# Inverse transform with the spectrum as the moving operand, variance from the spectrum, and x1 stored with columns on partitions

**Profile.** How to read it: one execution, slowest core, us unless ns; L and a number is a source line. 1 busy time by engine, 2 the same in 40 slices (tenths; PEclk the granted TensorE clock), 3 DMA queues, 4 the chain that set the end, 5 groups by cost and what they waited for, 6 DMA issues and landing times.

```text
span 952.3 us, 12674 instructions
## 1 busy us (share of the span) xinstructions
PE 928.2 (97%) x4272; PEld 767.5 (81%) x4272; DVE 666.7 (70%) x1028; ACT 413.3 (43%) x695; POOL 245.5 (26%) x201
## 2 busy tenths in 40 slices
PE   6999999999999999999999999999999999999995
PEld 6988888888888888888888788887787877877874
DVE  7978898889787632856376732247777688697796
ACT  5543424343255434324433442244436645545545
POOL 1200000000012107300820082008833333343434
PEclk9999999999999999999999999999999999999998
DMA  7112221303238512433243367320203003002002
GB/s 268 46 54 102 110 88 68 121 31 132 110 145 305 191 35 88 177 128 127 77 176 133 146 224 261 132 89 23 67 1 133 1 0 134 0 0 88 1 1 88
DMA packets 34316, 97.65 MB, mean 103 GB/s; under 512 B 3552, under 2 KB 5728, under 8 KB 33376
## 3 DMA queue, kind: packets, MB, share of 16 engines
q1 hardware_dynamic: 20160, 51.49, 15.0%
q10 hardware_dynamic: 9504, 28.84, 8.6%
q0 software_dynamic: 4608, 16.78, 5.0%
HBM read 64.59 MB, written 32.51 MB: 102 GB/s over the span
## 4 chain that ended last, share of the span: by engine, by line
PE 89%; DVE 4%; issue 3%; POOL 2%; ACT 2%; DMA 1%; SPq 0%; DVEq 0%; ACTq 0%; POOLq 0%
PE ps L1506 25%; PE ps L1507 24%; PE ps L1508 24%; PE ps L1662 8%; PE ps L1663 7%; POOL wrk L557 1%; PE ps L1603 1%; DVE praw L1377 1%; DMA ev<-wT_d 1%; POOL arena L646 0%; DVE arena L1066 0%; DVE wrk L1387 0%; DVE ev L1459 0%; DVE arena L1073 0%; POOL act_h L642 0%
## 5 line engine op out<-in xcount | busy, mean ns | idle before, releaser
L1506 PE MATMUL ps<-rhs,arena 128*128 128x512 f32 x576 | 224.6, 390 | 1.5 <-DVE rhs L1335 1.2
L1507 PE MATMUL ps<-rhs,arena 128*128 128x512 f32 x576 | 224.4, 390 | 0.0
L1508 PE MATMUL ps<-rhs,arena 128*128 128x512 f32 x576 | 224.1, 389 | 0.0
L1377 DVE SCALAR_TENSOR_TENSOR praw<-ps,gus,praw 128x512 f32<-128x512 f32 x264 | 183.2, 745 | 58.1 <-PE ps L1663 57.8
L1151 DVE TENSOR_TENSOR hid<-act_h,hid 128x512 fp32r<-128x512 f32 x64 | 54.9, 857 | 157.7 <-ACT hid L775 157.7
L1662 PE MATMUL ps<-rhs,arena 128*128 128x512 f32 x352 | 139.1, 395 | 1.7 <-DVE rhs L1341 1.1
L1663 PE MATMUL ps<-rhs,arena 128*128 128x512 f32 x352 | 137.2, 390 | 0.0
L1506 PEld LDWEIGHTS ps<-rhs,arena 128*128 128x128 f32 x576 | 108.2, 188 | 24.8 <-issue 2.5
L1508 PEld LDWEIGHTS ps<-rhs,arena 128*128 128x128 f32 x576 | 108.1, 188 | 22.8
L1507 PEld LDWEIGHTS ps<-rhs,arena 128*128 128x128 f32 x576 | 108.2, 188 | 21.9
L731 ACT ACTIVATE ev<-ps 128x512 f32<-128x512 f32 x96 | 56.7, 596 | 112.8 <-PE ps L1508 99.0
(11 more groups left out here) (178 smaller groups left out, 1403.6 us busy)
## 6 DMA issues: line engine op xcount, KB each, us to landing
praw<-w_d POOLq DMA_DIRECT2D x18, 512.0 KB, 3.8
wrk<-w_d POOLq DMA_DIRECT2D x14, 512.0 KB, 4.8
gu_d<-gu_out ACTq DMA_DIRECT2D x11, 512.0 KB, 2.8
dn_d<-dn_out ACTq DMA_DIRECT2D x11, 512.0 KB, 2.8
arena<-gu_d ACTq DMA_DIRECT2D x11, 512.0 KB, 4.1
arena<-dn_d ACTq DMA_DIRECT2D x11, 512.0 KB, 4.5
stage<-xT_d SPq DMA_DIRECT2D x4, 1024.0 KB, 4.7
spill_t<-wrk SPq DMA_DIRECT2D x8, 512.0 KB, 3.1
```

The costliest lines, as they stand in the source:

```text
L1377: stt(acc(j, i), ps[:, bank[first][name, j, g]], gus[:, 2 * j + i, g:g + 1], acc(j, i), ALU.mult, ALU.add).then_inc(dve_c, VC.step(f"{name ...
L1506: nc.tensor.matmul(o, w_h, x_h, start=first, stop=False)
L1507: nc.tensor.matmul(o, w_h, x_l, start=False, stop=False)
L1508: return nc.tensor.matmul(o, w_l, x_h, start=False, stop=last)
```

**Starting point.**

| what | value |
| --- | --- |
| time, median of 3 (range) | 954.27 us (954.27 to 954.55) |
| the profiled execution, its span | 954.23 us, 952.3 us |
| TensorE busy | 928.2 us, 97% of the span, 4272 matmuls |
| VectorE, ScalarE, GpSimd busy | 666.7, 413.3, 245.5 us |
| 456 to 540 us (a tile of stage B with decoding of FP4 weights): TensorE, VectorE busy | 84.0, 51.9 us of 84 |
| 632 to 722 us (mostly the first tile of stage C) | 87.3, 65.1 us of 90 |
| 722 to 797 us (second tile of stage C) | 74.6, 60.2 us of 75 |
| 797 to 871 us (third tile of stage C) | 73.7, 59.1 us of 74 |
| granted TensorE clock | 1.00 up to 871 us, 0.96 after |

**Reference program.**

```python
x_hat = fft(x)
attn  = cumsum(conj(fft(x@Wq)) * fft(x@Wk) * fft(x@Wv), axis=-2)
x_hat = x_hat + attn
t_args = conj(fft(x@Ws)) * x_hat
h = relu(concat(t_args.real, t_args.imag) @ W1 + b1) @ W2 + b2     # W1 1024x2048, W2 2048x1024
x_hat = x_hat + fft(x@Wt) * complex(h) - fft(x@Ws) * t_args         # the spectrum z
x1 = layernorm(x + real(ifft(x_hat)))                               # no weights
gate, up = split(x1 @ w_gu.T)                                       # 2 x 1408, FP4 weights
y  = (silu(gate) * up) @ w_down.T
out = layernorm(x1 + y / sqrt(mean(y*y) + 1e-6))
```

**Patch.** The inverse transform takes the table as the stationary operand (128 of its columns suffice, by symmetry) and z as the moving one, 512 wide. Its result has columns on partitions, in an order that the host undoes. The variance of a row is computed from the power of the spectrum, summed over partitions by a matmul with ones; the mean is left out by zeroing one entry of the table. Normalizing is a multiplication by a reciprocal of 128x512. x1 is stored as it is (x1t), and is loaded straight as the operand of stage C. For the residual a second copy is made: VectorE transposes 32x32 blocks in place, the copy is stored (x1b), and 16 DMAs a tile gather it in pieces of 32 floats. The last tile's work moves partly into the second tile of stage C. The PE transposes go, and the order of the steps at the tile boundaries of stage C is changed.

```diff
-PE_EXTRA = {10 + s: [f"ifft{s}"] for s in range(KT)}
+PE_EXTRA = {9: ["re"], 10: ["im"], 11: ["power"]}
+ACT_EXTRA = {3: ["zhi0"], 5: ["sq0"], 7: ["zhi1"], 9: ["sq1"], 10: ["re1", "phi"], 11: ["im1"], 12: ["vcp", "std"]}
+DVE_EXTRA = {4: ["zlo0"], 8: ["zlo1"], 9: ["pow_r", "pow_i", "pow"], 10: ["s0", "s1", "plo"],
+             11: ["d0", "d1", "minus", "plus"], 12: ["rstd"], 13: ["norm0", "norm1"], 14: ["turn0", "turn1", "turn2", "turn3"]}
...
+PE_C = {0: {8: ["re"], 9: ["im"]}, 1: {0: ["power"]}}
+DVE_C_LATE = {0: {5: ["zlo0"], 7: ["zlo1"], 8: ["pow_r", "pow_i", "pow"], 9: ["plo"]}, 1: {1: ["rstd"], 3: ["turn0", "turn1"], 4: ["turn2", "turn3"]}}
+DVE_C_BETWEEN = {1: {(0, 1): ["minus"], (0, 2): ["plus"], (2, 1): ["norm0"], (2, 2): ["norm1"]}}
...
-            def ifft(t, s, last=False):
-                for p in range(2):
-                    for c in range(2):
-                        z = [zz[:, l, m, s * P:(s + 1) * P] for l in range(2)]
-                        mm = product(o[:, p * HALF:(p + 1) * HALF], z, f, c == 0, c == 1)
+            def inverse(t, name, in_ffn=False):
+                for i in range(2):
+                    elif i == 0 and name == "im":
+                        pe.wait_ge(dve_b, VB.at(t, "s1"))
+                    m = 2 * i + (name == "im")
+                    mm = product(own_bank(name, i, in_ffn), f, z, True, True)
+            def total_power(t, in_ffn=False):
+                one = all_ones[:, 0:1].to_broadcast([P, P])
+                nc.tensor.matmul(o, one, arena[:, SLOT_POWER, 0], start=True, stop=False)
+                nc.tensor.matmul(o, one, arena[:, SLOT_POWER, 1], start=False, stop=True
-            def transpose(k, to, sem_pe, steps):
-                for s in range(KT):
-                    mm = nc.tensor.transpose(ps[:, to, s * P:(s + 1) * P], stage[:, s, k * P:(k + 1) * P], ident[:, :])
...
+            def unfold(t, name, in_ffn):
+                if name in ("s0", "s1", "d0", "d1"):
+                    tt(to, own_bank(part, 0, in_ffn), other, ALU.subtract if name[1] == "1" else ALU.add)
+                elif name == "minus":
+                    tt(wrk[:, 0:2], wrk[:, 2:4], wrk[:, 4:6], ALU.subtract)
+                else:
+                    tt(wrk[:, 2:4], wrk[:, 2:4], wrk[:, 4:6], ALU.add)
+            def normalize(t, name):
+                if name == "rstd":
+                    nc.vector.reciprocal(std_bc, std_bc)
+                else:
+                    tt(wrk[:, i:i + 2], wrk[:, i:i + 2], std_bc..to_broadcast([P, 2, TT]), ALU.mult)
+            def turned(t, name):
+                dve.wait_ge(st_x1t, stored(t))
+                nc.vector.transpose(wrk[:, i], wrk[:, i])
...
+            def rows(to, t, done):
+                sp.wait_ge(st_x1b, stored(t + 1))
+                for s in range(KT):
+                    src = x1b_d[t, :, :, s * P:(s + 1) * P].rearrange("k (a c) (b r) -> b c (k a) r", c=32, r=32)
+                    for b in range(P // 32):
+                        sp.dma_start(to[32 * b:32 * b + 32, s].rearrange("c (g r) -> c g r", r=32), src[b])
...
             def t_out(t, ms):
-                    if m >= 2:
-                        act.wait_ge(st_x1[m - 2], stored(t - 1))
+                    act.wait_ge(st_x1b, stored(t - 1))
```

More of the change, by code:

```diff
@@ L38 @@
 N_BW = 2 * NH
[L39 removed]
+SLOT_IDFT, SLOT_POWER = 32, 33
 NSLOT = 34
@@ L206, in c_names @@
             to += [f"gate{j}_{g}", f"up{j}_{g}"]
-            dve += ["rstd", "norm0", "norm1"] if (j, g) == (NI - 1, 1) else []
+            if j == NI - 1 and g:
+                dve += [f"rlo{k}" for k in ((g - 1,) if g < KT - 1 else (KT - 2, KT - 1))]
+            if j == 0 and g >= 1:
+                dve += ["rstd", "norm0"] if g == 1 else [f"norm{g - 1}"]
+            if j == 1 and g == 1:
+                dve += ["norm3"]
         if j >= 2:
@@ L225, in c_names, with block_step, c_ring @@
             act.append("std")
[L226 to L229, removed]
     return pe, act, dve, pool
-def c_ring(first):
+def block_step(kind, t, j):
+    return (t + 1, f"{kind}P") if j == NI - 1 else (t, f"{kind}{j}")
+def c_ring(t):
     order = []
@@ L238, in c_ring, with build @@
             order += [("gate", j, g), ("up", j, g)]
-        if first and j in IFFT_AFTER:
-            order += [("ifft", s) for s in IFFT_AFTER[j]]
+        for name in PE_C.get(t, {}).get(j, []):
+            order += [(name, i) for i in range(BANKS.get(name, 1))]
     return order
-def build(nc, xT, wT, dft, idft, w12, gu_words, dn_words, gu_scales, cst, shl, ident_d, out):
+def build(nc, xT, wT, dft, idft, w12, gu_words, dn_words, gu_scales, cst, shl, out):
     ctx = ExitStack()
@@ L306, in build @@
         st_t, st_u, st_g = sem("st_t"), sem("st_u"), sem("st_g")
-        st_x1 = [sem(f"st_x1_{i}") for i in range(KT)]
-        st_out = sem("st_out")
+        st_x1b = sem("st_x1b")
+        st_x1t, st_out = sem("st_x1t"), sem("st_out")
         w_sum, w_dif, w_hi = sem("w_sum"), sem("w_dif"), sem("w_hi")
@@ L359, in evs, with acc, hid_c, own_bank @@
             return ev[:, a_slot(sig, p, c) % NBANK]
[L362 to L366, removed]
+        def acc(t, j, i):
+            return praw[:, i, (t * NI + j) % 2]
+        def hid_c(t, j):
+            return arena[:, hid_slot(t * NI + j)]
         y_c = ev[:, 0:KT]
[L370 to L378, removed]
+        last_h = acc(NT - 1, NI - 2, 0)
+        residual_c = hid[:, :, :, :].rearrange("q a b n -> q (a b) n").bitcast(F32)
+        std_bc, other = wrk[:, 4], wrk[:, 1]
+        def own_bank(name, i, in_ffn):
+            return ps[:, bank[PE_C_TILE[name]][name, i] if in_ffn else 6 + (i if name in BANKS else 1)]
         def gu_raw(i):
@@ L423, in _ @@
         def _(sp):
-            for q in (st_t, st_u, st_g, *st_x1):
+            for q in (st_t, st_u, st_g, st_x1t, st_x1b):
                 sp.sem_inc(q, 16)
@@ L537, in _ @@
[L537 to L543, removed]
+            load_x1t(1)
+            sp.wait_ge(pe_b, PB.at(NT - 1, f"w2_{NH - 1}"))
+            rows(residual_c, 0, ld_res)
+            sp.wait_ge(dve_c, VC.at(0, "rlo3"))
+            load_x1t(2)
+            store_x1(NT - 1)
@@ new lines, in _ @@
+            for t in range(2, NT):
+                sp.wait_ge(dve_c, VC.at(t - 1, "z3"))
+                rows(residual_c, t - 1, ld_res)
+                sp.wait_ge(dve_c, VC.at(t - 1, "rlo3"))
+                if t + 1 < NT:
+                    sp.wait_ge(st_x1t, stored(NT))
+                    load_x1t(t + 1)
+                else:
+                    rows(stage, t, ld_last)
+                for s in range(KT):
+                    sp.wait_ge(dve_c, VC.at(t, f"norm{s}"))
+                    sp.dma_start(out_v[t - 2, s], wrk[:, s]).then_inc(st_out, 16)
@@ L639, in gated, with ffn @@
             def gated(t, j, between=()):
-                pool.wait_ge(act_c, AC.at(t, f"silu{j}"))
+                tile, name = block_step("silu", t, j)
+                pool.wait_ge(act_c, AC.at(tile, name))
                 pool.wait_ge(dve_c, VC.at(t, f"up{j}_3"))
-                tt(act_h[:, :], act_h[:, :], acc(j, 1), ALU.mult).then_inc(pool_c, GC.step(f"mul{j}"))
+                tt(act_h[:, :], act_h[:, :], acc(t, j, 1), ALU.mult).then_inc(pool_c, GC.step(block_step("mul", t, j)[1]))
                 spectra(NT, between)
[L644 to L648, removed]
+                tile, name = block_step("hi", t, j)
+                pool.wait_ge(act_c, AC.at(tile, name))
+                h = hid_c(t, j)
+                tt(h[:, 1], act_h[:, :], h[:, 0].bitcast(F32), ALU.subtract).then_inc(pool_c, GC.step(block_step("lo", t, j)[1]))
+            def ffn(t, beside):
                 for j in range(NI):
@@ L655, in ffn @@
                             steps = steps[1:]
+                    elif t:
+                        gated(t - 1, NI - 1)
                     spectra(NT, steps)
[L657 to L663, removed]
+            for t in range(NT):
+                ffn(t, {} if t else POOL_C)
             pool.wait_ge(rows_rstd, 1)
@@ L792, in std_b, with squares @@
[L792 to L797, removed]
-                for n in names:
-                    if n[:3] == "odd":
-                        odd(t, int(n[3:]), last)
+            def squares(t, p):
+                act.wait_ge(dve_b, VB.at(t, f"zlo{p}"))
+                nc.scalar.activation(wrk[:, 2 * p:2 * p + 2], wrk[:, 2 * p:2 * p + 2], ACT.Square
+                                     ).then_inc(act_b, AB.step(f"sq{p}"))
@@ new lines, in extra @@
+            def extra(t, names, in_ffn=False):
+                for n in names:
+                    if n[:3] == "zhi":
+                        zhi(t, int(n[3:]))
+                    elif n[:2] == "sq":
+                        squares(t, int(n[2:]))
+                    elif n == "phi":
+                        power_hi(t)
+                    elif n in ("re1", "im1"):
+                        other_half(t, n[:2], in_ffn)
+                    elif n == "vcp":
```

(220 more changed lines are left out.)

413 lines of the change are left out of this document (166 added, 247 removed).

**Outcome.** About level: a run takes 0.45% more time than it did.

The changed kernel took 958.56 us (median of 5, 957.75 to 959.15) against 954.27 us: a ratio of 1.0045, 95% interval 1.003 to 1.006. The forecast was 940 us, range 932 to 951: the time lies above the range, and the change, which was to gain 1.5%, lost 0.4%.

A forecast was written before the change was run, and what follows sets the result against it. The prediction took TensorE, busy 97% of the span, to bound the kernel where the change acts. It summed 954 - 22 + 3 + 3 + 3, and 1 for the reciprocal, to about 942, leaned to 940 us, range 932 to 951.

The forecast's parts named there:

- the 21 us of gain: TensorE's queue over four tiles: shorter matmuls and removed PE transposes together save about 21 us.
- allowed 10: Delays given back across stages B and C: 3 + 3 + 3 us, and 1 for the reciprocal.
- 10 us for shorter matmuls: Inverse on TensorE: 14 matmuls 512 wide replace four groups of twelve 256-wide a tile, saving about 10 us over four tiles.
- 10.6 us for the transposes: TensorE: PE transposes removed, 2.64 us a tile, 10.6 us over four tiles.
- The step that failed: Stage B: the inverse's second half waits for sums made after a hidden split, about 1 us in each of three tiles.
- read as slack: Stage B: VectorE has long waits for ScalarE before its hidden splits, 95.4 us, though its queue is in order.
- 1.5 us in each of two tiles with decoding: Stage B, steps 11 to 14: VectorE's new work beside the decoding pushes the last splits back, 1.5 us in each of two tiles.
- up to 1 us a tile for the reciprocal: Wide reciprocal on VectorE: if it takes several ordinary operations' time, each of four tiles loses up to 1 us more.
- the 7 that were counted: VectorE: about eleven more 512-wide operations and a 128x512 reciprocal, some 7 us a tile.
- Three us were allowed in its second tile: Stage C's second tile: VectorE busy 60 of 75 us and a four-bank ring, so extra operations may cost 3 us.
- the tile boundaries at 1 us of gain: Stage C: tidier tile boundaries may add 1 us to the saving.
- The way to the other side: Tile boundaries: turns and next outputs wait for stores, TensorE waits 8 us each, about 960 us; slower had chance 0.09.

**Why the forecast was wrong.**

**The main cause.** The change takes about 21 us out of TensorE's queue and puts two of its new products, the second half of the inverse and the power product, where they must wait in every one of three stage B tiles. With only these two products moved one MLP step later, the kernel took 944.16 us, ratio 0.9875 to the kernel before, where the changed kernel has 1.0045: 16 us, made of three waits of 2.70 us, three of 1.34 us and two stretches of 3.4 us at half clock, 15.5 us by the trace. Counted by stage, the changed kernel misses the 21 us of gain and its span is 4.7 us longer besides, some 26 us: 15.5 in these three tiles, 8.9 in stage C, 1.1 before them. The forecast had allowed 10.

**The saving was right where it can be read, in stage B.** The forecast counted 10 us for shorter matmuls and 10.6 us for the transposes. From the last split of the operand in the MLP tile before (353.31 and 354.42 us; 355.95 with the two products moved) to the last product of the hidden layer,

```profile
639.46 0.39 PE L1508 MATMUL ps<-hid,arena 128*128 128x512 f32 x1
```

in the kernel before,

```profile
645.78 0.39 PE L1562 MATMUL ps<-hid,arena 128*128 128x512 f32 x1
```

in the changed one and

```profile
630.88 0.39 PE L1562 MATMUL ps<-hid,arena 128*128 128x512 f32 x1
```

with the two products moved, the three tiles take 286.2, 291.4 and 274.9 us. The last figure is about 11 us below the first, where the sum for these tiles is 3 x 2.56 (inverse, 5.76 less 3.2) + 2.64 (transposes of one tile) = 10.3 us, and the wait of 1.2 us that the kernel before had there is gone.

**The step that failed** is the one that said that the second half of the inverse waits "about 1 us in each of three tiles" for sums made behind a hidden split. The mechanism was named, but its size was 2.70 us, so 8.1 us where 3 were allowed, and the same wait of the power product, 1.34 us in each tile, 4.0 us, was put at nothing. What the price left out is where the chain starts: the relu can start at the end of the first-layer product, but the split behind it cannot, because it overwrites what the second-layer product still reads. It starts when that product ends, which is when TensorE wants the sums. The profile before could have shown it. The 95.4 us of VectorE's waits for ScalarE before hidden splits were read as slack, but ScalarE's own half of the split (L775) waits there for TensorE, 86.4 us before 64 splits, 1.35 us each:

```profile
L775 ACT ACTIVATE hid<-act_h 128x512 fp32r<-128x512 f32 x64 | 40.5, 633 | 86.9 <-PE ps L1508 86.4
```

So these waits are the sign of a loop that TensorE itself closes. Any product that TensorE has in its queue right behind the second-layer product and that depends on work behind the split waits for all of split and work.

**The clock was left out.** The forecast's sum has no term for it; it cost 2 x 1.7 = 3.4 us, and its price hangs on the same waits. It fell behind two of the three 2.7 us waits in the changed kernel; the mean clock over the execution was 0.993, and 0.996 with the products moved. With only the power product moved the ratio was 1.0024: in the trace 4.0 us of waits went, and a third stretch at half clock took 1.7 back.

**VectorE's added work in stage B was priced too high.** The forecast allowed 1.5 us in each of two tiles with decoding and up to 1 us a tile for the reciprocal (4 us for four tiles, of which its sum took 1). In the changed kernel TensorE never waits for a hidden split. VectorE's busy time grew by 25.4 us, 6.4 a tile, near the 7 that were counted; over half of it is the reciprocal of 128x512, which takes 3.35 us, five times a wide operation; with it done twice in every tile the kernel took 968.76 us, 8.4 us more than the changed kernel, so it fits once and not twice.

**Stage C was half right.** Three us were allowed in its second tile. There TensorE waits 0.63, 1.00 and 0.37 us for the ring. In the first tile, gate and up products wait 1.50 and 0.50 us for ring banks that still hold the inverse, until VectorE has made its sums. At the change to the third tile the restart of the ring at bank 4 adds 2.68 us; the forecast had put the tile boundaries at 1 us of gain. With the ring continued alone the ratio was 1.0024 against 1.0045, and the last matmul started only 1.0 us earlier, since the rest of the wait came back in small pauses. Stage C as a whole, from the last hidden product to the last matmul, takes 300.7 us where it took 302.3 us, against some 10.5 us of removed TensorE work (2.56 + 3 x 2.64), so 8.9 us are missing. TensorE's waits of 0.3 us and more in it grew from 2.4 us (three) to 8.5 us (nine), which is 6 of them; the rest is in shorter pauses. Apart from the ring's numbering these were not tried by a run, so their cause is read from the trace alone.

**The way to the other side was the wrong one.** It was said that VectorE's block transposes (the turns) and the next tile's outputs wait for stores, 8 us at each boundary, and that this would give about 960 us. The measured 958.56 us is near that number by luck. The turns do wait (0.61 us at 448 us) and ScalarE waits 2.81 us for the second store at 455 us, but TensorE doesn't wait at a boundary of stage B. The gathering loads cost nothing that could be measured: with contiguous pieces of the same bytes, which leave the residual's values in another order, the ratio was 1.0051 against 1.0045.

**What to carry to other kernels.**

Before a step is put between others of the busiest engine's queue, follow back each of its inputs: if the chain passes through an instruction that waits for the step just ahead in that same queue (a write to a buffer that it reads, too), the wait is the whole chain, in every iteration, however idle the other engines look. Here one step later was enough, since the chain then had a whole iteration to run. When a ring of buffers is shared out statically, check the place where one tile's numbering meets the next, above all when a tile has gained one use.

**What was not expected of the hardware.**

- Waits of TensorE of about 2.7 us were enough for half clock, but not each time: two of three in stage B of the changed kernel, two of three with only the power product moved, none behind the 2.68 us wait of stage C with both products moved (granted clock 1.00 from 782.6 to 786.0 us), and one behind it with only one moved. A shorter one was enough too: with the reciprocal done twice, a wait of 1.89 us that ended at 551.72 us was followed by a granted clock of 0.58 from 551.7 to 555.1 us. The stretches lasted about 3.4 us and cost about 1.7 us each, so a wait of 2.7 us cost up to 4.4. What decides it in the single case stays open.
- VectorE's reciprocal of 128x512 took 3.35 us, its transpose of 32x32 blocks of the same size 0.68 us, as much as an addition (0.68 us). The Trainium skill's page "VectorE: DVE Perf Modes", section "First, the fixed hardware budget", says that the reciprocal is an iterative divide with a repeat count of eight; here it cost five times an addition, which is the number to reckon with.
- The residual's loads, 16 a tile of 64 KB, landed in 2.4 us each (median of 48) in pieces of 128 bytes, and in 2.0 us in contiguous pieces of 2 KB.
